# Two and four PSUM banks in place of three and three for scores and search pieces

### What is the reference?

```
Q = rope(layernorm(x) @ Wq); K = rope(ctx @ Wk); V = ctx @ Wv     # 16 / 4 / 4 heads of 64
scores = Q K^T / 8 + rel_pos_bias[head, clip(|row - key|, 0, 383)]
attn = softmax(where(mask, scores, -1e9))
x = x + (attn V) @ Wo
x = x + tanh(layernorm(x) @ W @ W1 @ W2 + bias)
```

### What was edited?

The scores' tensor in PSUM (`s_ps`) gets two banks and the search pieces' (`a_ps`) four; the other two banks hold the sums. The waits of the search follow the new number: a piece waits for the one four before it, or, behind the place of the row maxima, for that place's reader; the first four pieces of a half wait for the last of the half before. The work and its order on each engine stay.

```diff
--- before.py
+++ after.py
@@ -77,8 +77,8 @@
 LOADS = -(-KEYS // LOAD)
 LOAD_TILES = LOAD // P
 FIRST_PIECE = 3
-A_BUFS = 3
-S_BUFS = 3
+A_BUFS = 4
+S_BUFS = 2
 P_BUFS = 8
 SEEN_BUFS = 6
 STEPS = HALVES * TILES
@@ -1021,14 +1021,14 @@
                     if u == 0 and c // 2 not in {k // 2 for _, k in ORDER[0][:i]}:
                         pe.wait_ge(s_ks[c // 2], groups * 16)
 
-                    if i >= A_BUFS and i != row_place + 2:
-                        read(pe, h, u, i - A_BUFS if i > row_place + 2 or i < row_place else i - A_BUFS + 1)
-                    elif first_unit and i == row_place + 2:
+                    if i >= A_BUFS and i != row_place + A_BUFS - 1:
+                        read(pe, h, u, i - A_BUFS if i >= row_place + A_BUFS or i < row_place else i - A_BUFS + 1)
+                    elif first_unit and i == row_place + A_BUFS - 1:
                         read(pe, h, u, row_place - A_BUFS)
-                    elif i == row_place + 2:
+                    elif i == row_place + A_BUFS - 1:
                         pe.wait_ge(s_max, unit(h, u))
                     elif not first_unit:
-                        read(pe, *last, (SEEKS - 2, SEEKS - 1, SEEKS - 3)[i])
+                        read(pe, *last, (SEEKS - 1, SEEKS - 4, SEEKS - 3, SEEKS - 2)[i])
                     w = piece_width(c)
                     pe.matmul(a_ps[:, bank(u, i), 0:w], q_seek[:, u, r * P:(r + 1) * P],
                               k_seek[:, c * PIECE:c * PIECE + w], start=True, stop=True).then_inc(s_seek, 1)
```

### Where does the old version spend its time?

How to read it: one execution, slowest core, us unless ns; L and a number is a source line. 1 busy time by engine, 2 the same in 40 slices (tenths; PEclk the granted TensorE clock), 3 DMA queues, 4 the chain that set the end, 5 groups by cost and what they waited for, 6 DMA issues and landing times. The chain is left out here.

```text
span 1903.1 us, 48182 instructions
## 1 busy us (share of the span) xinstructions
PE 1799.3 (95%) x18614; PEld 1131.7 (59%) x18614; DVE 1746.5 (92%) x2749; ACT 1628.1 (86%) x3219; POOL 470.1 (25%) x422
## 2 busy tenths in 40 slices
PE   4896999999999999999999999999999999999997
PEld 1351566666656666666656666666656666666667
DVE  6865899999999999999999999999999999999995
ACT  2646899999989899999989999999989999999963
POOL 3751222222121222222221212221222212122220
PEclk9998999999999999999999999999999999999999
DMA  7556000000002100000103000000113000000100
GB/s 253 191 176 198 22 6 27 7 27 7 32 19 79 38 6 28 6 27 7 35 25 96 18 7 23 6 28 6 38 36 93 7 27 7 6 24 6 35 2 12
DMA packets 49078, 80.48 MB, mean 42 GB/s; under 512 B 6448, under 2 KB 28080, under 8 KB 48848
## 3 DMA queue, kind: packets, MB, share of 16 engines
q1 hardware_dynamic: 48848, 77.39, 12.8%
HBM read 58.84 MB, written 18.53 MB: 41 GB/s over the span
## 5 line engine op out<-in xcount | busy, mean ns | idle before, releaser
L1124 ACT ACTIVATE prob<-s_ps 128x512 f32<-128x512 f32 x1632 | 981.1, 616 | 133.7 <-DVE s_ps L1238 103.6
L1249 DVE TENSOR_TENSOR prob_lo<-prob 128x1024 bf16<-128x1024 f32 (+1 forms) x816 | 869.7, 1071 | 40.1 <-ACT prob L1124 36.6
L1074 PE MATMUL o_ps<-values,prob 128*128 128x129 f16 x6528 | 789.3, 221 | 2.5 <-ACT o_sb L1130 0.3
L1112 ACT ACTIVATE seen<-a_ps 128x512 bf16<-128x512 f32 (+1 forms) x1264 | 756.4, 606 | 11.9 <-PE a_ps L1033 10.7
L1076 PE MATMUL o_ps<-values,prob_lo 128*128 128x65 f16 x6528 | 745.8, 193 | 0.0
L1074 PEld LDWEIGHTS o_ps<-values,prob 128*128 128x128 bf16 x6528 | 605.8, 98 | 194.7 <-ACT o_sb L1130 8.8
L1076 PEld LDWEIGHTS o_ps<-values,prob_lo 128*128 128x128 bf16 x6528 | 589.0, 98 | 176.1 <-issue 1.6
L1298 POOL TENSOR_TENSOR prob_lo<-prob 128x512 bf16<-128x512 f32 x272 | 339.8, 1249 | 1301.6 <-DVE prob_lo L1249 1301.6
L1033 PE MATMUL a_ps<-k_seek,q_seek 128*128 128x512 f16 (+1 forms) x1664 | 614.2, 375 | 39.2 <-DVE near_top L1158 9.2
L1055 PE MATMUL s_ps<-q_hihi,k_hilo 128*128 128x512 f16 x1632 | 620.3, 380 | 3.6 <-ACT prob L1124 3.6
L1056 PE MATMUL s_ps<-q_low,k_high 128*128 128x512 f16 x1632 | 619.3, 379 | 0.0
(11 more groups left out here) (124 smaller groups left out, 609.4 us busy)
## 6 DMA issues: line engine op xcount, KB each, us to landing
table<-bias_scr SPq DMA_DIRECT2D x16, 896.0 KB, 4.5
v_scr<-vst SPq DMA_DIRECT2D x13, 516.0 KB, 4.1
values<-v_scr SPq DMA_DIRECT2D x24, 258.0 KB, 2.9
k_scr<-parts SPq DMA_DIRECT2D x12, 512.0 KB, 3.7
k_hilo<-k_scr SPq DMA_DIRECT2D x48, 128.0 KB, 2.9
q_scr<-parts SPq DMA_DIRECT2D x8, 512.0 KB, 3.4
q_hihi<-q_scr SPq DMA_DIRECT2D x64, 64.0 KB, 2.2
ctxT<-in_ctxT SPq DMA_DIRECT2D x13, 256.0 KB, 5.8
```

The source lines that it names most:

```text
L1074: pe.matmul(acc, prob_hi[:, buf(h, s), rows, 1], values[:, t, :], start=(place == 0 and r % 2 == 0), stop=False, skip_group_check=True)
L1112: act.activation(to, a_ps[:, bank(u, i), 0:w], ACT.Copy).then_inc(s_copy, 1)
L1124: act.activation(prob[:, buf(h, s), :], s_ps[:, s % S_BUFS, :], ACT.Exp, scale=1.0 / SCALE).then_inc(s_exp, 1)
L1249: dve.tensor_tensor(prob_lo[:, bufs, :], prob[:, bufs, :], prob_hi[:, bufs, :, 1], ALU.subtract).then_inc(s_lo, 1)
```

### How long did it take before?

| | before |
|---|---|
| measured, median of 3 | 1904.47 us |
| profiled execution, its own time | 1904.91 us |
| its span | 1903.1 us |
| TensorE busy | 1799.3 us (95%) |
| VectorE busy | 1746.5 us (92%) |
| ScalarE busy | 1628.1 us (86%) |
| 300 to 1700 us: TensorE, VectorE, ScalarE busy | 1375.01, 1344.47, 1282.99 of 1400 us |

### What was expected?

The prediction took TensorE to set the pace where the change acts. From 1904.5 us it added 41 us of band-tile stalls and took off 10 us for the fourth search bank: 1935 us, range 1906 to 1972 us.

### Did it help?

The edit cost 1.5% of the run time.

| | before | after |
|---|---|---|
| measured, median | 1905.45 us (4 runs) | 1933.38 us (4 runs, 1931.66 to 1934.70) |
| ratio to the kernel before | | 1.0147 (95% interval 1.013 to 1.0165) |
| profiled execution: its time, its span | 1904.91, 1903.1 us | 1932.85, 1931.1 us |
| TensorE, VectorE, ScalarE busy, 300 to 1700 us | 1375.01, 1344.47, 1282.99 us | 1376.33, 1319.73, 1269.60 us |

What follows compares the result with a forecast made beforehand.

Steps and rivals of the forecast that it cites:

- TensorE sets the pace: Around the band tiles: score matmuls start 1.00 us apart, back to back with other work, so new TensorE waits lengthen the kernel.
- Ordinary tiles are safe with two banks: Score tiles without bias: exponential ends at 1004.05, bank wanted again at 1004.60, so half a microsecond to spare.
- 0.15 us a band tile: TensorE's estimated stall for each of 272 band tiles, whose bias addition delays the exponential; 41 us in all.
- a lateness of 0.04 us: Band tile's exponential ends at about 1005.64, while TensorE wants its bank at 1005.60.
- a hand-over of 0.03 us: From the end of VectorE's bias addition to the exponential, 0.03 us, counted on top in a band tile's stall.
- a weight load of 0.10 us: TensorE's weight load, hidden under a matmul before the change, counted on top in a band tile's stall.
- lateness as something that comes on top: Band tiles where VectorE comes to the bias late: the stall is longer; no size given.
- The fourth search bank gives back 10 us: Search pieces: of TensorE's 14.8 us waiting, 9.2 for near pieces on VectorE and 5.6 for ScalarE's copies, 10 us saved.
- The strongest way to the other side: Exponential frees the bank just in time, fourth search bank evens out late ScalarE and VectorE turns: about 1893 us; faster 0.12.

### Why the prediction of a slowdown to 1935 us was right

The main cause: VectorE's bias addition of 0.75 us stands between the scores and the exponential of each of the 272 band tiles, and with two score banks TensorE has to wait for that exponential before it may write the score tile two behind, which takes the same bank. In 225 of the 272 cases that tile started within 0.08 us of the exponential's end; with three banks the tile that takes the same bank did so in 6. These waits cost 41.9 us, read from the starts of the score matmuls in the two traces; the other steps, with the fourth search bank, give 13.5 us back. With the addition cut to half its columns (0.49 us) the distance between two and four banks and three and three fell from 28 to 1.9 us and the cases from 225 to 39, while the bias began as late as before. So it is the length of this chain that two banks can't hold.

- *TensorE sets the pace, so a new wait goes to the end.* It held. From one score tile to the next it takes 1.00 us without a wait, and the first and the last score tile moved apart by 28.4 us where the time grew by 28.

- *Ordinary tiles are safe with two banks, with half a microsecond to spare.* It held. Their bank was free 0.60 us early in the median, and only 73 of 1,358 started within 0.08 us of the exponential they waited for, at a cost of 1.7 us together. With two score banks and three search banks the kernel took 35 us more, with 42.4 us of loss two behind the band tiles and 8.6 us less in all other steps.

- *0.15 us a band tile, 41 us in all.* The sum was right, 41.9 us and 0.154 us each, the make-up of it not, so the close hit is partly luck. I had put each stall together from a lateness of 0.04 us, a hand-over of 0.03 us and a weight load of 0.10 us that would come into the open. The traces leave no room for that weight load: the tile two behind starts 0.65 us after the exponential begins, of which the exponential takes 0.60 and the hand-over 0.05. Where VectorE begins the bias 0.63 us behind the scores, that makes a stall of 0.08 us. What brings the mean up to 0.154 is mostly VectorE coming late: in the 112 tiles where it began more than 0.65 us behind the scores, 25.3 us were lost, 0.23 each. I had named lateness as something that comes on top and not sized it. A smaller part, 7.9 us, lies in 32 steps that are shorter than the others (0.89 us), which I had left out. The weight load that did not come and these two roughly cancel.

- *The fourth search bank gives back 10 us, out of TensorE's waits for near pieces and ScalarE's copies.* By itself it gave 7.9 us (1897.78 against 1905.67 us), but from elsewhere, and as the difference of two larger terms. It removed waits around the row maxima, which hold one search bank until ScalarE has copied them: steps of 1.75, 1.50 and 1.48 us became 1.24, 0.99 and 1.00. The wait of TensorE's search matmuls for ScalarE's copies, which I expected to shrink, grew from 5.6 to 14.0 us, 13.2 of them at the first piece of a half, which now takes the bank of the last piece before it. With the fourth search bank alone the steps where a half's search begins grew by 15 us in 14 heads, against 19.5 us saved around the row maxima.

- *The strongest way to the other side, that 0.04 us is within the error of the modelled ends and the search bank wins, for 1893 us.* It did not come. The bare lateness was 0.08 us rather than 0.04, and VectorE's late turns and the shorter steps added about as much again.

The two halves add up: 34.8 us for two score banks alone and -7.9 us for the fourth search bank alone make 26.9, and the change measured 28 us. One thing stays open: with the halved addition two and four banks should have been some 8 us faster than three and three and were 1.9 us slower. Of that, 6.2 us still lie behind band tiles, most of it in the last head, where a step takes only 0.78 us; the rest is not explained.

### What carries over to other kernels?

How many banks a ring needs is read from the longest chain that holds one, not from the usual one: here the ordinary tile's bank was free half a microsecond early, one in six tiles came 0.08 us late or more, and that one sixth decided. Where the bounding engine's busy time stays flat, compare the starts of one instruction from step to step and sum the differences by kind of step: 41.9 us showed there, of which the list of matmul waits gave 7.3, and even with the weight loads' waits no more than 30.1 (8.9 before). And when a ring is resized, look at what happens where it starts anew: a count of 53 leaves 2 over a ring of three and 1 over a ring of four, and with four the first piece of a round had to wait for the last one of the round before.

### What did the runs show of the hardware?

The same kind of addition on VectorE, 128x512 in float32, took 0.74 to 0.76 us with one input and the output in PSUM, in all 272 cases of the kernel before, though GpSimd's subtraction from SBUF overlapped each of them by 0.4 us or more. With both inputs and the output in SBUF, in the run with three and three banks in which the addition read the bias table alone and wrote to a tile that nobody reads, its time hung on which of the two engines began first. In the 113 cases in which VectorE began, 0.15 to 0.16 us ahead, its addition took 0.74 us and GpSimd's subtraction 1.48 us, where 114 of the 272 subtractions had taken 1.04 us in the kernel before. In the 159 cases in which GpSimd began, VectorE's addition ended 0.55 us after GpSimd's subtraction ended, each time, whether 0.55 or 0.98 us of that were left when it began; it took 1.10 to 1.53 us. Three such pairs in that run's timeline, GpSimd first in two and VectorE first in the last:

```profile
999.92 1.42 POOL L1297 TENSOR_TENSOR prob_lo<-prob 128x512 bf16<-128x512 f32 x1 [2.36 <-DVE prob_lo L1248]
1000.37 1.52 DVE L1237 SCALAR_TENSOR_TENSOR beside<-table,keep 128x512 bf16<-128x512 f32 x1
...
1004.05 1.16 POOL L1297 TENSOR_TENSOR prob_lo<-prob 128x512 bf16<-128x512 f32 x1 [2.70 <-DVE prob_lo L1248]
1004.23 1.53 DVE L1237 SCALAR_TENSOR_TENSOR beside<-table,keep 128x512 bf16<-128x512 f32 x1
...
1040.02 0.74 DVE L1237 SCALAR_TENSOR_TENSOR beside<-table,keep 128x512 bf16<-128x512 f32 x1
1040.17 1.48 POOL L1297 TENSOR_TENSOR prob_lo<-prob 128x512 bf16<-128x512 f32 x1 [4.78 <-DVE prob_lo L1248]
```

The Trainium skill, in "SBUF — State Buffer", section "Who interferes with whom", says that a VectorE instruction with two inputs in SBUF contends with a GpSimd instruction that reads SBUF, and one with at most one such input does not, outside the two-port modes; this trace agrees, with 1.52 us against 0.75. With the operand moved from PSUM to SBUF to take the addition out of the chain, the kernel with three and three banks was 69 us slower (1974.54 against 1905.67 us).
